# Row attention with the values stationary in four 32-column tiles, a second set of products for the sums, and the packing by transfers

**Trace summary.** How to read it: one execution, slowest core, us unless ns; L and a number is a source line. 1 busy time by engine, 2 the same in 40 slices (tenths; PEclk the granted TensorE clock), 3 DMA queues, 4 the chain that set the end, 5 groups by cost and what they waited for, 6 DMA issues and landing times. The chain is left out here.

```text
span 4797.9 us, 117425 instructions
## 1 busy us (share of the span) xinstructions
PE 4275.9 (89%) x31264; PEld 3921.6 (82%) x31264; DVE 3296.4 (69%) x12005; ACT 3777.1 (79%) x8002; POOL 1485.1 (31%) x2612
## 2 busy tenths in 40 slices
PE   7999999999999999997999758999769995699987
PEld 6999999999999999997777658888758884698886
DVE  5666666666666666664989606877879992288888
ACT  6999999999999999996989725666669993377666
POOL 2111111111111111111444303444544440155445
PEclk8999999999999999999999879999989997899999
DMA  3444344444444444444588789999537787899973
GB/s 84 107 107 106 105 107 106 106 106 106 107 107 105 106 106 106 106 106 115 147 222 221 204 256 294 307 312 300 166 119 211 228 244 223 262 319 312 307 252 115
DMA packets 908883, 843.09 MB, mean 176 GB/s; under 512 B 65441, under 2 KB 822689, under 8 KB 904609
## 3 DMA queue, kind: packets, MB, share of 16 engines
q1 hardware_dynamic: 908704, 841.22, 59.8%
HBM read 471.87 MB, written 234.88 MB: 147 GB/s over the span
## 5 line engine op out<-in xcount | busy, mean ns | idle before, releaser
L242 DVE TENSOR_REDUCE at_row_max<-at_bank_s 128x2 f32<-128x512 f32 x1024 | 707.1, 690 | 692.2 <-PE at_bank_s L379 662.4
L404 PE MATMUL at_banks_o<-at_v_one,at_pT 128*128 128x99 f32 x8192 | 1069.8, 273 | 0.0
L404 PEld LDWEIGHTS at_banks_o<-at_v_one,at_pT 128*128 128x128 f32 x8192 | 1000.0, 191 | 1.0 <-ACT at_pT L319 0.2
L319 ACT ACTIVATE at_pT<-at_bank_sT 128x512 f32<-128x512 f32 x1024 | 614.9, 601 | 171.2 <-PE at_bank_sT L391 171.1
L332 ACT ACTIVATE at_packed<-at_parts 32x512 fp32r<-32x512 f32 x1024 | 643.7, 629 | 15.1
L211 POOL TENSOR_TENSOR at_x_bias<-at_x_res,at_proj_bias 128x256 f32<-128x256 f32 x256 | 186.5, 729 | 1313.3 <-DMA at_x_res<-in_x 1313.3
L391 PE MATMUL at_bank_sT<-at_packed 128*128 128x256 f32 x2048 | 520.7, 336 | 0.1
L379 PE MATMUL at_bank_s<-at_packed 96*128 96x256 f32 x2048 | 480.2, 316 | 8.7 <-DVE at_row_max L242 5.4
L325 ACT ACTIVATE at_packed<-at_bank_kq 32x256 fp32r<-32x256 f32 x1024 | 383.4, 374 | 17.2 <-PE at_bank_kq L415 1.9
L427 PE MATMUL at_bank_kq<-at_zT,at_w 128*128 128x256 f32 x1024 | 285.6, 402 | 91.2 <-ACT at_packed L325 88.2
L391 PEld LDWEIGHTS at_bank_sT<-at_packed 128*128 128x128 f32 x2048 | 330.4, 192 | 13.5 <-ACT at_packed L325 0.3
(11 more groups left out here) (200 smaller groups left out, 10711.9 us busy)
## 6 DMA issues: line engine op xcount, KB each, us to landing
at_packed<-at_parts SPq DMA_DIRECT2D x2048, 64.0 KB, 2.0
ab<-po_ab_out SPq DMA_DIRECT2D x16, 4096.0 KB, 24.1
to_a_in<-ab SPq DMA_DIRECT2D x128, 512.0 KB, 6.3
to_b_in<-ab SPq DMA_DIRECT2D x128, 512.0 KB, 7.3
ab<-pi_ab_out SPq DMA_DIRECT2D x16, 4096.0 KB, 24.3
ti_a_in<-ab SPq DMA_DIRECT2D x128, 512.0 KB, 6.3
ti_b_in<-ab SPq DMA_DIRECT2D x128, 512.0 KB, 7.3
at_x_in<-in_x SPq DMA_DIRECT2D x256, 128.0 KB, 2.2
```

Of the source, the lines that this page charges most:

```text
L242: nc.vector.tensor_reduce(row_max[s.buf(0)][:, :, h], bank_s[:].rearrange("p (t k) -> p t k", t=QT), AX_X, ALU.max).then_inc(row_max_set, 1)
L319: nc.scalar.activation(pT[s.buf(-1)][pair][:, t, :, :].rearrange("p h q -> p (h q)"), bank_sT[t][:], ACT.Exp, scale=SCALE).then_inc(p_set, 1)
L404: last = nc.tensor.matmul(banks_o[:, q, h * O_COLS:(h + 1) * O_COLS], pT[s.buf(-2)][h // 2][:, t, h % 2, q * P:(q + 1) * P], v_one[s.buf(- ...
```

**Timings so far.**

- time, median of 3 runs: 4813.82 us (4812.94 to 4814.64)
- the profiled execution, its own time: 4800.12 us
- its span: 4797.9 us
- PE, busy in the span: 4275.9 us (89%)
- PEld: 3921.6 us (82%)
- ACT: 3777.1 us (79%)
- DVE: 3296.4 us (69%)
- POOL: 1485.1 us (31%)
- granted TensorE clock, mean of the span: 0.966

**Computes.**

```python
def _L0_conv_ref(z, ln_g, ln_b, w_qkv, b_qkv, w_proj, b_proj):   # z: 1 x 256 x 256 x 128
    zn = (z - mu) * jax.lax.rsqrt(var + EPS) * ln_g + ln_b
    qkv = (zn @ w_qkv + b_qkv).reshape(B, L1, L2, 3, H, hd)      # H = 4, hd = 32
    q, k, v = (qkv[..., 0, :, :], qkv[..., 1, :, :], qkv[..., 2, :, :])
    attn = jnp.einsum('brqhd,brkhd->brhqk', q, k) * scale
    attn = jax.nn.softmax(attn, axis=-1)
    out = jnp.einsum('brhqk,brkhd->brqhd', attn, v).reshape(B, L1, L2, D)
    return z + out @ w_proj + b_proj
x = _L0_conv_ref(x, ...)      # the attention
x = _L1_conv_ref(x, ...)      # two triangle products
```

**Modification.**

- `weighted` is turned round. The values of a head (32 columns) are the weights, in the tile of 32 columns of the array that belongs to that head, and 256 columns of `pT` move past them: 8 matmuls for the result, already turned. A second set of 8 with a block of ones as weights gives each sum in 32 rows.
- The result comes out as `attT` after a reciprocal of 128 x 256 sums and one multiplication; the transposes back and ScalarE's copy of them are gone.
- ScalarE writes the high part of keys and queries twice in one operation, and four transfers of three blocks each fill the rows 0 to 95 of `packed`, where eight transfers of one block and four ScalarE copies did. The maxima of all heads come out in 32 rows, are negated in one operation for all four heads, and constant rows of the keys pick those of each head.
- GpSimd normalises the rows, which VectorE did. The scores have two banks in PSUM in place of one. The order of each engine's work in a slot is redone, and the projection comes a slot earlier.

```diff
-        K_LO, K_HI, Q_HI, Q_LO = range(4)
-        parts = [sb(f"parts{i}", [P, 4, T], F32R) for i in range(2)]
+        BLOCKS = 3
+        K_HI, Q_LO, Q_HI, K_LO = 0, 1, 3, 4
+        parts = [sb(f"parts{i}", [P, 2 * BLOCKS, T], F32R) for i in range(2)]
...
+        max_keys = sb("max_keys", [P, H, T])
         packed = [sb(f"packed{i}", [P, H, 2, T], F32R) for i in range(4)]
-        PACK_DMAS = 2 * H
-        v_one = [sb(f"v_one{i}", [P, QT, H, HD + 1]) for i in range(4)]
+        PACK_DMAS = H
+        v = [sb(f"v{i}", [P, QT, H, HD]) for i in range(4)]
+        ones = sb("ones", [P, HD])
...
-        bank_T, bank_kq, bank_v, bank_s = bank("bank_T"), bank("bank_kq"), bank("bank_v"), bank("bank_s")
+        bank_T, bank_kq, bank_v = bank("bank_T"), bank("bank_kq"), bank("bank_v")
+        bank_s = [bank(f"bank_s{i}") for i in range(2)]
         bank_sT = [bank(f"bank_sT{i}") for i in range(2)]
-        banks_o = ctx.enter_context(nc.psum_tensor("at_banks_o", [P, QT, 512], F32))
...
+        bank_o = bank("bank_o")
+        OUT, SUM = slice(0, T), slice(T, 2 * T)
...
-                            for block, first in ((1, K_LO), (2, K_HI)):
-                                sp.dma_start(packed[to][HD * block:HD * (block + 1), h, :, :].bitcast(F32),
-                                             parts[b][HD * h:HD * (h + 1), first:first + 3:2, :].bitcast(F32)).then_inc(packed_moved[to], 16)
+                            sp.dma_start(packed[to][0:PARTS, h, :, :].rearrange("p a t -> p (a t)").bitcast(F32),
+                                         parts[b][HD * h:HD * (h + 1), :, :].rearrange("p n t -> p (n t)").bitcast(F32)).then_inc(packed_moved[to], 16)
+                    if s.has(-1):
+                        wait(sp, x_bias_set, s.row(-2))
+                        sp.dma_start(x_res[s.buf(-1)][:], x_v[s.row(-1)]).then_inc(res_loaded[s.buf(-1)], 16)
...
+                        for t in range(QT):
+                            last = nc.gpsimd.tensor_scalar(xn[b][:, t, :], x_in[b][:, t, :], mean_var[b][:, t, 0:1], rstd[b][:, t:t + 1],
+                                                           ALU.subtract, ALU.mult)
+                        last.then_inc(xn_set, 1)
...
+                    if s.has(-3):
+                        b = s.buf(-3)
+                        dve.wait_ge(proj_done, s.row(-2))
+                        dve.wait_ge(x_bias_set, s.row(-2))
+                        wait(dve, y_stored[b], s.turn(-3) * 16)
+                        nc.vector.tensor_tensor(y[b][:], bank_v[:, QT * D:2 * QT * D].rearrange("p (t c) -> p t c", t=QT), x_bias[b][:],
...
-                        for t in range(QT):
-                            last = nc.vector.tensor_scalar(xn[b][:, t, :], x_in[b][:, t, :], mean_var[b][:, t, 0:1], rstd[b][:, t:t + 1],
-                                                           ALU.subtract, ALU.mult)
-                        last.then_inc(xn_set, 1)
...
+                        dve.wait_ge(pv_done, s.row(-1))
+                        nc.vector.reciprocal(recip[:], bank_o[:, SUM]).then_inc(recip_set, 1)
+                        dve.wait_ge(recip_set, s.row(-1))
+                        wait(dve, proj_done, s.row(-2))
+                        nc.vector.tensor_tensor(attT[:], bank_o[:, OUT], recip[:], ALU.mult).then_inc(att_set, 1)
...
-                        dve.wait_ge(pv_done, s.row(-1) * H)
-                        for pair in range(H // 2):
-                            last = nc.vector.reciprocal(recip[:, :, 2 * pair:2 * pair + 2], own_sums(pair)[:, :, :, HD])
-                        last.then_inc(recip_set, 1)
...
+                        nc.vector.tensor_copy(max_hl[b][:, :, 0:2 * H:2], row_max[b][:]).then_inc(max_hi_set, 1)
...
-                        for h in range(H):
-                            last = nc.scalar.activation(packed[s.buf(-1, 4)][MAX_ROWS, h, QUERIES, :], bank_kq[HD * h:HD * (h + 1), 0:T], ACT.Copy, scale=-1.0)
-                        last.then_inc(neg_max_set, 1)
-                    if s.has(1):
-
-                        act.wait_ge(hi_split, s.row(2))
-                        wait(act, sT_done, s.row(-2) * UNITS)
-                        for h in range(H):
-                            last = nc.scalar.activation(packed[s.buf(1, 4)][0:HD, h, :, :].rearrange("p a t -> p (a t)"),
-                                                        parts[s.buf(1)][HD * h:HD * (h + 1), K_HI:Q_HI + 1, :].bitcast(F32).rearrange("p a t -> p (a t)"), ACT.Identity)
-                        last.then_inc(hi_packed, 1)
+                        nc.scalar.activation(packed[s.buf(-1, 4)][MAX_ROWS, :, QUERIES, :],
+                                             bank_T[MAX_ROWS, T:2 * T].rearrange("p (a t) -> p a t", a=1).to_broadcast([HD, H, T]), ACT.Copy,
+                                             scale=-1.0).then_inc(neg_max_set, 1)
...
-                        nc.scalar.activation(parts[s.buf(2)][:, K_HI:Q_HI + 1, :].rearrange("p a t -> p (a t)"), bank_kq[:], ACT.Identity).then_inc(hi_split, 1)
+                        nc.scalar.activation(parts[s.buf(2)][:].rearrange("p (a n) t -> p a n t", a=2)[:, :, 0:BLOCKS:2, :],
+                                             bank_kq[:].rearrange("p (a n t) -> p a n t", a=2, n=1).to_broadcast([P, 2, 2, T]), ACT.Identity).then_inc(hi_split, 1)
                     exps(0)
+                    exps(1)
...
-                    def weighted(h):
-
-                        if s.has(-2):
-                            pe.wait_ge(p_set, s.row(-2) * UNITS + (h // 2 + 1) * QT)
-                            if h == 0:
-                                wait(pe, att_set, s.row(-2))
-                            heads = slice(FIRST_HEAD[h], FIRST_HEAD[h] + WIDE)
-                            for q in range(QT):
-                                for t in range(QT):
-                                    last = nc.tensor.matmul(banks_o[:, q, h * O_COLS:(h + 1) * O_COLS], pT[s.buf(-2)][h // 2][:, t, h % 2, q * P:(q + 1) * P],
-                                                            v_one[s.buf(-2, 4)][:, t, heads, :].rearrange("p h d -> p (h d)"),
-                                                            start=(t == 0), stop=(t == QT - 1))
-                            last.then_inc(pv_done, 1)
+                    def weighted(cols, stationary):
+
+                        for t in range(QT):
+                            for h in range(H):
+                                last = nc.tensor.matmul(bank_o[HD * h:HD * (h + 1), cols], stationary(t, h), pT[s.buf(-2)][h // 2][:, t, h % 2, :],
+                                                        start=(t == 0), stop=(t == QT - 1))
+                        return last
 
                     scores(0)
+                    scores(1)
                     if s.has(-1):
                         pe.wait_ge(max_split, s.row(0))
-                        if s.has(1):
-                            pe.wait_ge(lo_split, s.row(2))
+                        if s.has(2):
+                            pe.wait_ge(zT_copied, s.row(3))
                         for t in range(QT):
-                            last = nc.tensor.matmul(bank_kq[:, t * P:(t + 1) * P], max_hl[s.buf(-1)][:, t, :, :].rearrange("p h d -> p (h d)"), ident_bf[:],
+                            last = nc.tensor.matmul(bank_T[MAX_ROWS, T + t * P:T + (t + 1) * P], max_hl[s.buf(-1)][:, t, :], ident_bf[:],
                                                     start=True, stop=True)
                         last.then_inc(maxT_done, 1)
-                    weighted(0)
-                    scores(1)
-                    weighted(1)
+                    if s.has(-3):
+                        pe.wait_ge(att_set, s.row(-2))
+                        if s.has(0):
+                            pe.wait_ge(v_copied, s.row(1))
+                        elif s.has(-4):
+                            pe.wait_ge(y_set, s.row(-3))
+                        for t in range(QT):
+                            last = nc.tensor.matmul(bank_v[:, (QT + t) * D:(QT + t + 1) * D], attT[:, t * P:(t + 1) * P], wp[:], start=True, stop=True)
+                        last.then_inc(proj_done, 1)
                     if s.has(2):
                         pe.wait_ge(zT_copied, s.row(3))
                         wait(pe, lo_split, s.row(2))
-                        if s.has(-1):
-                            pe.wait_ge(neg_max_set, s.row(0))
                         for i, cols in enumerate((slice(D, 2 * D), slice(0, D))):
                             last = nc.tensor.matmul(bank_kq[:, i * T:(i + 1) * T], w[:, cols], zT[s.buf(2)][:], start=True, stop=True)
                         last.then_inc(kq_done, 1)
+                    if s.has(-2):
+                        pe.wait_ge(p_set, s.row(-1) * UNITS)
+                        wait(pe, att_set, s.row(-2))
+                        weighted(OUT, lambda t, h: v[s.buf(-2, 4)][:, t, h, :])
                     scoresT(0)
+                    scores(2)
+                    if s.has(-2):
```

(115 more changed lines are left out.)

34 lines of the change are left out of this document (16 added, 18 removed).

**Predicted.** TensorE was taken to bound the attention: 8.64 - 3.76 + 2.4, about 7.3 us, plus 0.1 us of waits, gives 7.4 us a row; 1.24 us less in 256 rows saves 317 us, so 4,495 us, range 4,370 to 4,740.

**After the run.** Slower: a run takes 3.4% more time than it did.

The kernel after the change takes 4976.27 us (median of four runs, 4971.49 to 4979.10) beside 4813.38 us before: a ratio of 1.0344, 95% interval 1.0324 to 1.0364. It is 163 us slower; the forecast was 318 us faster.

A forecast was written before the change was run, and what follows sets the result against it.

The forecast's parts named there:

- waits between the three: Attention stage: waits between TensorE, ScalarE and VectorE, now closer in load, may keep 0.1 us a row.
- the reciprocal: VectorE's new reciprocal of 256 elements: 0.4 to 1.1 us, estimated from 162 ns for 4; VectorE stays under 6 us.
- the column tiles run side by side: TensorE's weighted sums: 32 records take 1.9 us with four column tiles side by side; 2.4 us allowed per row.
- The strongest rival: Column tiles don't run together: sums cost 7.4 us, TensorE 12.3 us a row, kernel about 5,750 us; slower given 0.12.
- TensorE's own need: TensorE's work on one attention row: 8.64 - 3.76 + 2.4, about 7.3 us.
- both drop behind TensorE: ScalarE at about 5 us and VectorE under 6 us a row both fall below TensorE's load.

**Why the prediction was wrong.**

It forecast 4,495 us from the load of each engine: TensorE falls from 8.64 to about 7.3 us a row, ScalarE and VectorE stay below, and waits between the three "may keep 0.1 us". The kernel took 4,976 us, slower than the 4,813 before.

**The main cause.** VectorE's new reciprocal of 128 x 256 sums takes 1.75 us and stands, in VectorE's order, between the third and the last of the row's four maxima. A row has four score products on TensorE, one a head, in two banks of PSUM by turns, and TensorE can't begin the second of the next row before that last maximum is taken, and nearly all of its other work stands behind it, the third score product too, for which VectorE waits in its turn. So more than half of TensorE's work on a row and most of VectorE's form one ring, 3.99 + 4.45 = 8.44 us at full clock, though neither engine was busy for more than 7.00 us of it. The ring leaves TensorE idle 1.15 to 1.44 us in each row, and with these gaps its clock was lowered in 125 of 226 rows: such a row took 10.00 us at a granted clock of 0.83, and the mean was 9.29 us. With the reciprocal cut to 4 elements (most results then go undivided), and nothing else changed, the kernel took 4,610 us; with its full length kept and TensorE's keys and queries moved into the gap, 4,612 us.

**How the loss divides.** Three useless matmuls in the gap brought the clock back to 1.00 and the row to 8.40 us, and the kernel to 4,748 us. So the lower clock costs 228 us, and without it the change would have gained about 59 us (4,748 beside 4,807 before, measured together). The rest of the gain that was forecast, some 260 us, is the ring at full clock: 8.40 us a row where 7.4 were forecast.

**Right: the column tiles run side by side.** The prediction allowed 2.4 us a row for the two sets of 16 records. Each takes 1.00 us to the next matmul's start, 2.0 in all; one behind the other they had been put at 7.4. "TensorE: Matmul & The Clock Gate" in the Trainium skill ("Part 3: Packing small matmuls — row/col tiling") states 2.38 times for three column tiles; the trace agrees in kind, with 32 records in 2.0 us where 0.23 us each would make 7.4, about 3.7 times for four tiles. The strongest rival, tiles that don't overlap, fell.

**Right: TensorE's own need.** It was put at 7.3 us a row. With the reciprocal of 4 elements, and two moves in the orders of GpSimd and SyncE that took away a second ring, TensorE was busy 98.87 of 100 us at 7.07 us a row, and the kernel took 4,389 us. That is the kernel that the sum described; it isn't the one that was built.

**Mis-sized: the reciprocal.** The estimate, 0.4 to 1.1 us, was drawn from one operation on 4 elements (162 ns), in which the fixed part hides the rate; it took 1.75 us. From 4 elements (0.17 us in the kernel with the short one) to 256 (1.748 us) it is 6.3 ns an element; the division's multiplication goes from 286 ns for 128 elements in the kernel before to 425 for 256, 1.1 ns an element. VectorE, which was to stay under 6 us a row, was busy 6.48. The Trainium skill says of this operation, in "VectorE: DVE Perf Modes" (First, the fixed hardware budget), that it divides iteratively with a repeat count of 8; the trace bears out a slow element, at nearly six times that of the multiplication.

**The step that failed: comparing loads, with 0.1 us a row for the waits.** Even with the reciprocal at 1.75 us VectorE was busy only 6.48 us of a slot, so "both drop behind TensorE" held for it, and the forecast took the time from that. It doesn't follow: what an engine does while another waits for it counts once round the ring. In place of the 0.1 us TensorE stood for 1.15 to 1.44 us in each row. That the order and not the load is at fault is shown by the run with keys and queries moved: same work, VectorE busy 83% of the time and not 69%, and 365 us faster. In the kernel before, TensorE was busy 96% of the attention and never waited for a row maximum; a quarter of the weighted sums stood between its first and second score product. The change put these two products side by side, made the weighted sums 1.6 us shorter and put longer work on VectorE's side. That this rearrangement closed the ring is read from the two orders; which part of it was enough wasn't tested.

**Missing: the clock.** The prediction took full clock for granted, as the attention before had it. With the gap in each row it was at its lower level, 1.2 of 2.4 GHz (a granted clock of 0.50), in a part of 125 of 226 rows, and the matmuls of keys and queries soon behind the gap took 1.91 us there in place of 1.03. With the gap filled the clock was 1.00 and the rows took 8.40 us in the mean. Rows at full clock had the same gap before them, so why one row is lowered and another not stays open.

**A second ring.** With the reciprocal out of the way the row stopped at 7.8 us, not at 7.1. The first explanation, GpSimd's normalisation behind its other addition, was wrong: putting it first gained 11 us, and a row still took 7.84 us. The load of the next input row was issued behind the four packing transfers (2.6 us of issuing, which wait for VectorE's split), and VectorE's statistics, which stand ahead of that split, waited for the load. Moving the load ahead gained 210 us more. That kernel also had the short reciprocal and the new order on GpSimd; what the load's move brings without either of them wasn't measured, and a kernel at 4,389 us that divides all its results isn't shown.

**What to carry to other kernels.**

When a change relieves a full engine, follow the waits round once more with the new durations: from one wait, through everything that stands in program order behind it, to the release of the same wait a row later. That sum is a floor of its own, beside the largest load; work that needs nothing from the ring should stand in front of the wait. An operation that an engine has done only on a few elements has no known rate yet: take its cost at the new size as a wide range, and ask what stands behind it.

**What wasn't expected of the hardware.**

- Gaps of 1.15 to 1.44 us in TensorE's work, once a row, went with a granted clock of 0.90 in the mean, with 101 rows at full clock (8.4 us) and 125 with a lowered part (10.0 us) in turns, behind gaps of the same length. Filled with useless matmuls, the stretch ran at 1.00, and the kernel was 228 us faster for doing more. With keys and queries moved into the gap the clock was 1.00 too, and with the short reciprocal, where a gap of 0.9 us in the mean was left, 0.99.
- The reciprocal's 6.3 ns an element on VectorE, beside 1.1 ns of the multiplication behind it.
- GpSimd took 795 ns for the normalisation of 128 x 128 that VectorE did in 340.
- The issue of four packing transfers of 192 KB held SyncE's queue for 2.6 us, so a load's place in that queue was worth 210 us once the reciprocal was short.
